# Layer-2 feed-forward: the order of the expert, shared and bias products, and where the experts are added

**Profiler page.** How to read it: one execution, slowest core, us unless ns; L and a number is a source line. 1 busy time by engine, 2 the same in 40 slices (tenths; PEclk the granted TensorE clock), 3 DMA queues, 4 the chain that set the end, 5 groups by cost and what they waited for, 6 DMA issues and landing times.

```text
span 283.3 us, 4107 instructions; the slowest of 8 cores (276.2 to 283.3 us)
## 1 busy us (share of the span) xinstructions
PE 220.8 (78%) x1442; PEld 161.9 (57%) x1442; DVE 183.5 (65%) x471; ACT 139.9 (49%) x313; POOL 93.2 (33%) x131
## 2 busy tenths in 40 slices
PE   1578697969985999978988997786586756986696
PEld 0366465747452757767867885662244443764595
DVE  5519877996999587775858475527889942455012
ACT  1216677565396787554302383104688951523320
POOL 4051221314554445454332841694222110101100
PEclk9979869979999899989997999789678985997579
DMA  6997992007000198994006990000000000000000
GB/s 138 250 348 281 309 331 121 0 0 301 11 1 0 39 333 261 317 343 150 0 0 164 340 338 1 0 0 2 0 0 0 5 2 0 0 2 0 0 0 19
DMA packets 7669, 31.22 MB, mean 110 GB/s; under 512 B 1993, under 2 KB 3666, under 8 KB 5346
## 3 DMA queue, kind: packets, MB, share of 16 engines
q1 hardware_dynamic: 7650, 30.98, 33.9%
HBM read 30.84 MB, written 0.13 MB: 109 GB/s over the span
## 4 chain that ended last, share of the span: by engine, by line
PE 33%; DVE 30%; ACT 11%; issue 10%; DMA 7%; POOL 6%; SPq 2%; POOLq 0%; ACTq 0%; DVEq 0%
PE PS L241 11%; DMA E_kv<-in_E_kv 4%; DVE small L1655 3%; PE PS L1390 3%; DMA back<-in_H_row 3%; PE PS L1223 2%; ACT front L961 2%; DVE C_stats L733 2%; POOL small L1628 2%; PE PS L866 2%; DVE front L1662 2%; POOL C_cross_kv L1871 2%; SPq L1969 2%; ACT front L1608 1%; DVE front L1780 1%
## 5 line engine op out<-in xcount | busy, mean ns | idle before, releaser
L241 PE MATMUL PS<-back,front 128*128 128x512 f32 (+1 forms) x52 | 25.0, 616 | 3.7 <-DVE front L794 3.0
L1390 PE MATMUL PS<-E_kv,ctxT 128*128 128x256 f32 x64 | 18.8, 446 | 5.9 <-DMA E_kv<-in_E_kv 5.2
L1608 ACT ACTIVATE front<-PS,small 128x1024 f32<-128x1024 f32 x16 | 19.3, 1209 | 5.9 <-POOL small L1628 5.9
L1655 DVE TENSOR_REDUCE small<-PS 128x1 f32<-128x1024 f32 x16 | 19.4, 1217 | 1.3 <-PE PS L1563 1.2
L1390 PEld LDWEIGHTS PS<-E_kv,ctxT 128*128 128x128 f32 x64 | 13.9, 225 | 8.8 <-issue 6.5
L961 ACT ACTIVATE front<-PS,C_top 128x128 f32<-128x128 f32 x32 | 11.3, 365 | 14.1 <-DVE C_top L1059 14.1
L741 POOL TENSOR_TENSOR C_rstd<-C_rstd,minus_half 128x4 f32<-128x4 f32 x12 | 12.4, 1030 | 15.4 <-DVE C_rstd L738 15.4
L1628 POOL TENSOR_SCALAR small<-small,ln 128x1 f32<-128x1 f32 x16 | 8.2, 512 | 25.9 <-DVE small L1655 25.9
L241 PEld LDWEIGHTS PS<-back,front 128*128 128x128 f32 x52 | 9.6, 200 | 12.3 <-issue 10.9
L241 PE MATMUL PS<-front,back 128*128 128x128 f32 (+1 forms) x104 | 15.5, 312 | 1.0 <-ACT front L1933 0.6
L899 PE MATMUL PS<-back,front 128*128 128x256 f32 x64 | 15.4, 384 | 0.9 <-POOL front L1020 0.8
(11 more groups left out here) (363 smaller groups left out, 578.3 us busy)
## 6 DMA issues: line engine op xcount, KB each, us to landing
back<-in_C_proj SPq DMA_DIRECT2D x1, 4096.0 KB, 17.6
back<-in_C_qx SPq DMA_DIRECT2D x1, 2048.0 KB, 26.3
back<-in_C_q SPq DMA_DIRECT2D x1, 2048.0 KB, 9.0
back<-in_F_w SPq DMA_DIRECT2D x2, 1024.0 KB
front<-in_B_gate SPq DMA_DIRECT2D x1, 1024.0 KB, 13.3
front<-in_B_up SPq DMA_DIRECT2D x1, 1024.0 KB, 15.6
front<-in_B_down SPq DMA_DIRECT2D x1, 1024.0 KB, 17.7
back<-in_C_kx SPq DMA_DIRECT2D x1, 1024.0 KB, 18.7
```

Source lines behind the costliest of these rows:

```text
L241: last = nc.tensor.matmul(dst, a, b, start=n == 0, stop=n == len(pairs) - 1)
L1390: nc.tensor.matmul(PS[:, bank, b * D:(b + 1) * D], ctxT[:, 2 * r + b, k, :], wE_kv[:, k, half * D:(half + 1) * D], start=k == 0 and b == 0 ...
L1608: nc.scalar.activation(E_e[:, u % 2], two(E_SCORES[u % 3]), ACT.Exp, scale=small[:, u:u + 1], bias=small[:, 48 + u:49 + u], accum_out=smal ...
L1655: nc.vector.tensor_reduce(small[:, 80 + u:81 + u], two(E_SCORES[u % 3]), AX.X, ALU.max).then_inc(E_top.sem, 1)
```

**Starting point.**

| | before |
|---|---|
| time, median of 3 runs | 286.94 us (284.02 to 295.39) |
| time of the profiled execution | 285.07 us |
| its span on the slowest core (core 0) | 283.3 us |
| spans of the eight cores | 276.2 to 283.3 us |
| TensorE busy | 220.8 us (78%) |
| VectorE busy | 183.5 us (65%) |
| ScalarE busy | 139.9 us (49%) |
| GpSimd busy | 93.2 us (33%) |
| mean granted TensorE clock, core 0 | 0.880 |
| chain that ended last | PE 33%, DVE 30%, ACT 11%, issue 10%, DMA 7% |

**Task.**

```python
logits = xf @ gate_w
top_logits, top_idx = jax.lax.top_k(logits, K)          # K = 2
top_gates = jax.nn.softmax(top_logits, axis=-1)
gates = jnp.sum(jax.nn.one_hot(top_idx, E, dtype=xf.dtype) * top_gates[..., None], axis=1)
h = gelu(jnp.einsum('nd,edh->neh', xf, w1) + b1)
out_e = jnp.einsum('neh,ehd->ned', h, w2) + b2
routed = jnp.einsum('ne,ned->nd', gates, out_e)
shared = gelu(xf @ shared_w1 + shared_b1) @ shared_w2 + shared_b2
return (routed + shared).reshape(B, S, D)
```

**Change tried.** On TensorE, the second products of the experts come first, and the shared product and the biases (weighted with the gates by a product with 9 rows) last. ScalarE copies the turned gates to SBUF after all gelus instead of after the first chunk. VectorE multiplies the gates of the experts with the layer's gate, and adds each expert's product with it straight into X; the shared sum is added from PSUM into X at the end. The tile `F_acc` and the copy into it go.

```diff
-        F_acc, n_ = view(front, n_, D)
...
-            pe.wait_ge(F_hs.sem, F_hs.at(0))
-            for m in range(2):
-                nc.tensor.matmul(PS[:, F_OUT, 0:D], F_h[:, NE + m, :], wF["sw2"][:, m, :], start=m == 0, stop=False)
-            pe.wait_ge(F_gTs.sem, F_gTs.at())
-            nc.tensor.matmul(PS[:, F_OUT, 0:D], F_gT[0:NE + 1, :], wF["b2"][0:NE + 1, :], start=False, stop=True).then_inc(F_shared.sem, 1)
             for n in range(NE // 2):
                 pe.wait_ge(F_hs.sem, F_hs.at((0, 1, 1, 2)[n]))
                 for m in range(2):
                     e = 2 * n + m
                     last = nc.tensor.matmul(PS[:, F_EXPERT[n], m * D:(m + 1) * D], F_h[:, e, :], wF["w2"][:, e, :], start=True, stop=True)
                 last.then_inc(F_expert.sem, 1)
+            for m in range(2):
+                nc.tensor.matmul(PS[:, F_OUT, 0:D], F_h[:, NE + m, :], wF["sw2"][:, m, :], start=m == 0, stop=False)
+            pe.wait_ge(F_gTs.sem, F_gTs.at())
+            nc.tensor.matmul(PS[:, F_OUT, 0:D], F_gT[0:NE + 1, :], wF["b2"][0:NE + 1, :], start=False, stop=True).then_inc(F_shared.sem, 1)
...
                 last.then_inc(F_hs.sem, 1)
-                if c == 0:
-                    act.wait_ge(F_gturned.sem, F_gturned.at())
-                    nc.scalar.copy(F_gT[0:NE + 1, :], PS[0:NE + 1, F_X, F_GT]).then_inc(F_gTs.sem, 1)
+            act.wait_ge(F_gturned.sem, F_gturned.at())
+            nc.scalar.copy(F_gT[0:NE + 1, :], PS[0:NE + 1, F_X, F_GT]).then_inc(F_gTs.sem, 1)
...
             dve.wait_ge(F_gates.sem, F_gates.at())
-            dve.wait_ge(F_shared.sem, F_shared.at())
-            ch.link(nc.vector.tensor_copy(F_acc, PS[:, F_OUT, 0:D]))
+            ch.link(nc.vector.tensor_scalar(F_one, F_lo, gates[:, 1, 2:3], None, ALU.mult))
             for n in range(NE // 2):
                 dve.wait_ge(F_expert.sem, F_expert.at(n))
                 for m in range(2):
                     e = 2 * n + m
-                    ch.link(nc.vector.scalar_tensor_tensor(F_acc, PS[:, F_EXPERT[n], m * D:(m + 1) * D], F_lo[:, e:e + 1], F_acc, ALU.mult, ALU.add))
-            add_to_x(F_acc, gates[:, 1, 2:3])
+                    ch.link(nc.vector.scalar_tensor_tensor(X[:], PS[:, F_EXPERT[n], m * D:(m + 1) * D], F_one[:, e:e + 1], X[:], ALU.mult, ALU.add))
+            dve.wait_ge(F_shared.sem, F_shared.at())
+            add_to_x(PS[:, F_OUT, 0:D], gates[:, 1, 2:3])
```

**Forecast.** The prediction took TensorE's order to hold back VectorE's chain, which sets the end of the stage. From 286.94 us less 1.55, and a little for the spread of earlier runs, it forecast 285.2 us, range 282.6 to 287.4.

**Effect.** New time over old: 0.9933, so faster.

| | before | after |
|---|---|---|
| time, median of 20 runs each | 286.87 us | 284.29 us |
| ratio after/before | | 0.9933, 95% interval 0.9907 to 0.9958 |
| time of the profiled execution | 285.07 us | 285.04 us |
| span of its slowest core | 283.3 us (core 0) | 283.3 us (core 3) |
| spans of the eight cores | 276.2 to 283.3 us | 276.0 to 283.3 us |

A forecast was written before the change was run, and what follows sets the result against it.

The forecast's parts named there:

- Main cause, expert products that come too late for VectorE: In F, TensorE's shared product and biases precede the expert products, holding back VectorE's additions; moving them takes away 1.59 us.
- neither the copy that went nor the new scaling of the gates counts again: On VectorE, the 0.42 us copy of the shared sum overlapped the expert products; the new gate scaling falls into idle time.
- its count of operations in a row, eight and one: VectorE makes eight additions from near 249.5 to near 253.7 us, then the last of 0.48 us, ending about 254.25 us.
- The moved work is hidden: Behind the expert products, TensorE ends the shared sum at 253.63 us, just there when VectorE's eight additions end near 253.7.
- The size, 1.55 us: F's last addition into X ends 1.55 us earlier, and this reaches the kernel's end, as everything behind hangs on X.
- its main term: 249.91 - 248.32 = 1.59 us of TensorE work goes from in front of the first expert product to behind the last.
- The gelus: On ScalarE, the last six gelus end about 0.25 us earlier than 250.28 us; the second pair is wanted at about 249.3.
- The clock: If the clock's rise in the last feed-forward comes no earlier together with the work, part of the gain is given back.
- The prediction's feared case: Last stage runs 3 us more TensorE work at half speed, costing 1.5 us or more; the median lands at 287.5 us.

**Why the prediction was right.**

It forecast 285.2 us (282.6 to 287.4) and 1.55 us less than before, within 2% with a chance of 0.95; measured were 284.29 us and, by a ratio of 0.9933 (0.9907 to 0.9958), about 1.9 us less. The range also holds the time before, 286.87 us, so the time alone says little for the mechanism; the stretch of time in which the change acts says more.

**Main cause, expert products that come too late for VectorE: right.** Before the change, in the feed-forward of layer 2 (F), TensorE did the shared product and the biases (1.48 us in the chain of waits: 0.86 and 0.62) ahead of the first expert product, and VectorE, whose nine operations in a row end the stage, began 2.76 us behind the hidden products. After it, VectorE begins 1.08 us behind them. From the end of the hidden products to the end of the last addition into X, all eight cores took 7.42 us before and 5.73 after; this stretch is 1.69 us shorter. With the new order alone, and the sum still kept in a tile of its own, they took 6.20 us: 1.22 of the 1.69 us. With the experts added straight into X alone, in the old order, they took 6.90 us: the other 0.52. Why straight into X counts at all: the new order takes away the place in which the copy of the shared sum was hidden, so that the shared sum needs an operation at the end; adding into X makes that operation the one that was there anyhow. The earlier start of VectorE is worth 1.68 us, and the new order alone gave 0.46 of it back to the extra addition. The prediction said that neither the copy that went nor the new scaling of the gates counts again; that holds for the change as a whole, as its count of operations in a row, eight and one, was right.

**The moved work is hidden: right.** The prediction put the end of the shared sum and the end of VectorE's eighth operation at the same time, near 253.7 us. It ended 0.15 us before it (253.61 against 253.76). With the shared product and the biases left out altogether, and still nine operations in a row on VectorE, the stretch was 5.74 us, so in their new place they cost nothing there.

**The size, 1.55 us: 0.14 too small.** The prediction's own figures give 255.78 - 254.25 = 1.53 us, and its main term, 249.91 - 248.32 = 1.59 us, is the distance of two groups of TensorE in the timeline: the work moved from in front of the first expert product. The first pair of experts also became shorter in the chain, from 1.08 to 0.88 us, once it no longer stood behind the product of the biases with its 9 rows (with the experts straight into X alone, in the old order, it stayed at 1.07); ahead of that product the weight loads are idle for 0.33 us in both kernels. So VectorE starts 1.68 us earlier, and TensorE is done 5.05 us behind the hidden products and not 5.25, as the prediction had it.

**The gelus: the step that missed, and came out without harm by luck.** The prediction said that without the copy in front of them the last six gelus end about 0.25 us earlier, the length of the copy. They ended about 1.1 us earlier: 1.90 us behind the hidden products before, about 0.8 after (246.48 + 2.88 = 249.36 against 248.56). It had counted the copy and not what the copy waits for. ScalarE stood idle for 1.09 us ahead of it, because TensorE turns the gates only when all hidden products are done. The copy in the kernel before (start, duration, and in brackets the idle time):

```profile
248.52 0.25 ACT L1742 COPY front<-PS 9x128 f32<-9x128 f32 x1 [1.09 <-PE PS L1714]
```

The Trainium skill, in "PSUM — Partial Sum Buffer", section "Engine vs sequencer instructions", states that the queues of ScalarE, VectorE and GpSimd are strictly first in, first out; the trace agrees, with six gelus standing behind that copy while it waited, though TensorE had done all hidden products, their inputs, before the copy began (248.38 us against 248.52). In the old order this delayed no product, as the first experts came late anyway: the eight expert products ran in one piece of 3.72 us. In the new order it would have: with the copy put back behind the first gelus the stretch was 6.41 us, 0.68 more. There the second chunk of gelus was done 1.42 us behind the hidden products, and TensorE was through with the first pair of experts after 0.97. So with only 0.25 us saved, as the prediction had it, TensorE would have waited about 0.2 us for the second pair (an estimate from these figures), and "the gelus don't stand in the way" would not have held. The place of the copy protects 0.68 of the 1.69 us, and the prediction treated it as a side matter.

**The clock: forecast as open, and no loss.** The prediction's feared case was that 3 us more of the last stage's TensorE work run at half clock and cost 1.5 us. From F's end to the last addition of the kernel into X the eight cores took 24.85 us on average before and 24.59 after, in one execution each. Of this the next stage took 5.97 and 5.59 us, and the last feed-forward 18.88 and 19.00. The difference in the next stage goes with the clock: before, four cores kept a granted clock of 1.00 in its first 2 us and took 5.55 to 5.66 us, and four had 0.54 to 0.67 and took 6.16 to 6.56; after, all had 0.85 or more and took 5.03 to 5.79. This may be the rest between 1.69 us and the measured 1.9, but the interval of 1.2 to 2.7 us is too wide to say so.

**What to carry to other kernels.**

Where one engine makes several products and another adds them up one by one, make first what the long chain of additions needs, and last what needs a single one, and see that the late sum can go in with the operation that ends the chain. Then look at every copy that waits for another engine inside a queue: what it costs is the wait ahead of it, on all that stands behind it, and a wait that was free in the old order may not be free in the new one. Where a change is worth less than 1%, find a stretch that is equal on all cores: here it gave 0.02 us, where the times gave an interval of 1.5.

**What the runs showed of the hardware.**

A wait of TensorE for the gelus cost more than it showed. With the gate copy put back behind the first gelus TensorE was idle for 0.49 us between two expert products, and the whole row of eight took 4.38 us against 3.62, 0.76 more. The weight loads were idle for 0.89 us at that place, which may be the reason.

A product with few rows is not cheaper. The 9-row product of the biases took 0.69 us, where two products with 128 rows took 1.03 together, and the weight loads were idle for 0.33 us ahead of it and for 0.33 us behind it (PEld are the weight loads, kernel before):

```profile
249.28 0.29 PEld L1720 LDWEIGHTS PS<-back,front 9*128 9x128 f32 x2 [0.33 <-issue]
249.28 0.69 PE L1720 MATMUL PS<-back,front 9*128 9x256 f32 x2
249.90 3.32 PEld L1725 LDWEIGHTS PS<-back,front 128*128 128x128 f32 x16 [0.33 <-ACT front L1738]
```

The Trainium skill, in "TensorE: Matmul & The Clock Gate", section "LDWEIGHTS (loading the stationary operand)", states that the load's time goes by the columns and not by the rows; the trace agrees, with 182 ns for a load of 9x128 and 190 ns for one of 128x128 in the kernel before, against 93 ns for one of 128x9.

The next stage was slowest on average where TensorE had been idle the longest ahead of it. In the stage behind F the eight cores took 6.26 us with the shared product and the biases left out and TensorE idle for 2.3 us ahead of it, 5.97 in the kernel before (idle for 2.2), and 5.59, 5.71 and 5.64 in the changed kernel, with the new order alone and with the experts straight into X alone, where TensorE was idle for 0.7, 1.2 and 1.7 us. With the gate copy put back it was 5.50 us (idle for 0.65). This is one execution of each, 1.7 us of idle time cost nothing against 1.2, and the moment at which the clock falls differs from core to core: in the kernel before, four cores kept 1.00 in the first 2 us of the stage and four had 0.54 to 0.67, behind the same idle time. So the link is seen here and not proved.
